# First keys' projection moved behind the sixth round of scores, its staging moved to VectorE, x1's transposes half a slot later

## The diff under test

TensorE's list: the projection of the first keys (`project(c, K0)`) goes from behind `times_v(b, 2)`, ahead of round 5's scores, to behind round 5's scores. `times_v(b, 3)` goes ahead of the first transpose of x1, and the second transpose of x1 goes from ahead of round 6's scores to behind them. The bias addition that stages K0 goes from ScalarE (ahead of its group 3 of round 4) to VectorE (ahead of its group 3 of round 5). VectorE's copy of the first x1 transpose goes from (5, 1) to (6, 0), its copy of the gate's output from (6, 1) to (6, 3), and ScalarE's copy of the second x1 transpose from (5, 3) to (6, 0). The first and the last pass, which are written apart, keep their order (`first`, `last`).

```diff
@@ TensorE, iteration(b) @@
                 scores(b, 4, False)
                 times_v(b, 2)
+
+                scores(b, 5, False)
                 project(c, K0)
-
-                scores(b, 5, False)
+                times_v(b, 3)
                 pe.wait_ge(proj_staged[K0], c + 1)
                 transpose_x1(f, 0)
-                times_v(b, 3)
+
+                scores(b, 6, False)
                 pe.wait_ge(x1T_copied[0], f + 1)
                 transpose_x1(f, 1)
-
-                scores(b, 6, False)
                 times_v(b, 4)
                 gate(f)
                 project_v(c, 0)
@@ ScalarE, iteration @@
-                        if (rnd, g) == ((5, 3) if first else (4, 3)) and not last:
+                        if (rnd, g) == (5, 3) and first:
                             stage_proj(c, K0)
-                        if (rnd, g) == (5, 3) and not first:
+                        if (rnd, g) == ((5, 3) if last else (6, 0)) and not first:
                             copy(x1T[:, 1, :], bank("x1T", 1, f), x1T_filled[1], f + 1, x1T_copied[1])
@@ VectorE @@
-            def stage_second(c, j):
+            def stage_here(c, j):
@@ VectorE, finishing(f, at, last) @@
-                if at == (5, 1):
+                if at == ((5, 1) if last else (6, 0)):
                     copy_x1T(f, 0)
-                if at == (6, 1):
+                if at == ((6, 1) if last else (6, 3)):
                     copy_logitsT(f)
@@ VectorE, iteration @@
+                        if prep and not first and (rnd, g) == (5, 3):
+                            stage_here(b + 1, K0)
                         if prep and (rnd, g) == (9, 0):
-                            stage_second(b + 1, K1)
+                            stage_here(b + 1, K1)
                         maxes(b, rnd, g)
                 if prep:
-                    stage_second(b + 1, Q1)
+                    stage_here(b + 1, Q1)
```

More of the change, by code:

```diff
@@ L1685, in copy_second_attn, with finishing @@
                 nc.vector.tensor_copy(attnT[:, 1, :], attn_ps[:]).then_inc(attn_copied[1], 1)
-            def finishing(f, at):
+            def finishing(f, at, last):
                 if at == (1, 2):
@@ L1732, in iteration @@
                         if not first:
-                            finishing(b - 1, (rnd, g))
+                            finishing(b - 1, (rnd, g), not prep)
                         if ln:
```

## What the kernel has to compute

```python
def xattn(q, k, v):                       # B=8, T=512, D=256, H=16, nd=16
    qh = (q @ w_q + b_q).reshape(B, T, H, nd).transpose(0, 2, 1, 3)
    kh = (k @ w_k + b_k).reshape(B, T, H, nd).transpose(0, 2, 1, 3)
    vh = (v @ w_v + b_v).reshape(B, T, H, nd).transpose(0, 2, 1, 3)
    score = einsum('bhqd,bhkd->bhqk', qh, kh) / sqrt(nd)
    score = where(causal, score, -inf)
    attn = softmax(score, axis=-2)
    return einsum('bhqk,bhkd->bhqd', attn, vh).transpose(0, 2, 1, 3).reshape(B, T, D) @ w_o + b_o
def ffn(x):
    chosen = argmax(einsum('bsh,eh->bse', x, gate_w), axis=-1)
    return x + einsum('bsef,bse->bsf', einsum('bsh,efh->bsef', x, expert_w), one_hot(chosen))
x = x + tanh(g_xattn) * xattn(layernorm(x), ctx, ctx)
x = x + tanh(g_ffn) * ffn(layernorm(x))
```

## Baseline

| what | before |
|---|---|
| time, median of 3 runs (lowest to highest) | 442.09 us (440.81 to 442.5) |
| profiled execution's own time | 440.7 us |
| span of its profile | 438.9 us |
| TensorE (PE) busy | 393.6 us, 90% of the span |
| VectorE (DVE) busy | 334.2 us, 76% |
| ScalarE (ACT) busy | 320.7 us, 73% |
| GpSimd (POOL) busy | 212.9 us, 49% |
| chain that ended last, shares by engine | PE 60%, issue 12%, DVE 11%, POOL 9%, DMA 3%, ACT 2% |
| granted TensorE clock, mean | 0.979 of full speed |

### One profiled run, no edit

The page is one execution under the profiler, slowest core; times in us unless marked ns, Lnnn a source line. Parts: engine busy times, 40 slices in busy tenths (PEclk is TensorE's granted clock), DMA queues, the critical chain, the costliest instruction groups (busy, mean ns, idle before and its releaser), DMA issues.

```text
span 438.9 us, 13090 instructions
## 1 busy us (share of the span) xinstructions
PE 393.6 (90%) x4094; PEld 232.4 (53%) x4094; DVE 334.2 (76%) x1062; ACT 320.7 (73%) x1150; POOL 212.9 (49%) x419
## 2 busy tenths in 40 slices
PE   3888999999999999999999999999978988959990
PEld 2454545564556455645564555455634545747870
DVE  4497889798978897889798979787979995642330
ACT  2278878797979787878787979797957797437740
POOL 5062371448245715571647165621551237675773
PEclk9999999999999999999999999999989999997996
DMA  7810231132113202230223010301030121466630
GB/s 254 265 47 4 70 94 32 52 94 53 47 54 89 65 32 59 84 96 2 62 81 97 28 39 28 96 0 24 24 97 1 40 74 42 154 222 197 193 115 26
DMA packets 41166, 34.37 MB, mean 78 GB/s; under 512 B 19718, under 2 KB 37263, under 8 KB 41136
## 3 DMA queue, kind: packets, MB, share of 16 engines
q1 hardware_dynamic: 36016, 24.10, 20.5%
q0 software_dynamic: 3456, 8.60, 5.5%
q10 hardware_dynamic: 1664, 1.32, 1.0%
HBM read 17.00 MB, written 10.57 MB: 63 GB/s over the span
## 4 chain that ended last, share of the span: by engine, by line
PE 60%; issue 12%; DVE 11%; POOL 9%; DMA 3%; ACT 2%; ACTq 1%; POOLq 0%; DVEq 0%; SPq 0%
PE scores_ps L855 14%; PE attn_ps L892 11%; PE misc_ps L747 7%; DVE neg_max L1464 6%; PE scores_ps L1032 6%; PE misc_ps L779 6%; PE misc_ps L766 5%; PE misc_ps L702 4%; POOL v_scaled L620 2%; POOL out_x L682 2%; PE scores_ps L871 2%; PE scores_ps L1014 2%; POOL x_ring L578 1%; PE scores_ps L747 1%; DMA ctx_in<-in_ctx 1%
## 5 line engine op out<-in xcount | busy, mean ns | idle before, releaser
L1178 ACT ACTIVATE probs<-scores_ps,neg_max 128x192 f32<-128x192 f32 (+7 forms) x512 | 250.5, 508 | 62.9 <-DVE neg_max L1464 57.7
L1464 DVE TENSOR_REDUCE neg_max<-scores_ps 128x1 f32<-128x192 f32 (+7 forms) x512 | 207.8, 442 | 37.5 <-PE scores_ps L871 37.0
L1178 ACT ACTIVATION_READ_ACCUMULATOR probs<-scores_ps,neg_max 128x1 f32 x512 | 108.0, 211 | 0.0
L855 PE MATMUL scores_ps<-queriesT,keys 32*128 32x512 f32 (+7 forms) x1024 | 101.9, 446 | 6.2 <-ACT probs L1178 5.1
L604 POOL TENSOR_TENSOR z_parted<-head_half,z_inv 128x16 f32<-128x16 f32 (+1 forms) x80 | 17.0, 212 | 161.5 <-DVE z_inv L1471 161.2
L892 PE MATMUL attn_ps<-probs,v_scaled 128*32 128x512 f32 (+7 forms) x1024 | 79.4, 418 | 1.4 <-POOL v_scaled L620 1.4
L855 PEld LDWEIGHTS scores_ps<-queriesT,keys 32*128 32x128 f32 x1024 | 46.7, 185 | 47.2 <-ACT probs L1178 40.2
L620 POOL TENSOR_TENSOR v_scaled<-v_rows,z_parted 128x128 f32<-128x128 f32 x128 | 49.6, 403 | 16.3 <-POOL z_parted L604 13.3
L1032 PE MATMUL scores_ps<-expertT,hT 128*128 x156 | 43.4, 404 | 2.0 <-DVE x_ring L1817 0.8
L871 PEld LDWEIGHTS scores_ps<-causal_bf,mask_rows 32*128 32x128 bf16 x640 | 22.6, 93 | 23.9 <-issue 15.3
L682 POOL DMA_INDIRECT out_x<-probs x30 | 29.4, 980 | 11.8 <-issue 6.7
(11 more groups left out here) (197 smaller groups left out, 468.1 us busy)
## 6 DMA issues: line engine op xcount, KB each, us to landing
ctx_in<-in_ctx SPq DMA_DIRECT2D x8, 512.0 KB, 3.5
probs<-regions SPq DMA_DIRECT2D x30, 130.0 KB, 2.3
x_ring<-in_x SPq DMA_DIRECT2D x7, 512.0 KB, 4.2
keys<-stage SPq DMA_DIRECT2D x112, 32.0 KB, 2.1
queriesT<-stage SPq DMA_DIRECT2D x14, 256.0 KB, 2.4
expert_rows<-in_L_ffn_expert_w SPq DMA_DIRECT2D x1, 2048.0 KB, 14.0
x_ring<-regions SPq DMA_DIRECT2D x9, 130.0 KB, 2.1
regions<-padding ACTq DMA_DIRECT2D x4, 130.0 KB
```

Source lines behind the costliest of these rows:

```text
L855: product = nc.tensor.matmul(score_columns(tiles[g] + m, queries(kb)), keys[h][rows, kb].rearrange("p s k -> p (s k)"), queriesT[h][rows, ...
L1178: nc.scalar.activation(probs[:, slot, g, 0:L], score_columns(n, L), ACT.Exp, bias=neg_max[:, slot, g:g + 1], accum_out=z_sum[:, slot, g:g ...
L1464: nc.vector.tensor_reduce(neg_max[:, blk % RING, g:g + 1], score_columns(n, queries(KEY_BLOCKS[blk % NKB])), AX_X, ALU.max, negate=True).t ...
```

## Expected

TensorE, nearly gapless, bounds the kernel. Losses of 1, 0.3 and 0.8 instead of 0.41 us against 0.7 saved were given as 1.2 us a pass, discounted to 1.1, times six: 6.5 us, so 448.5 us, between 443.5 and 452.

## Measured

Change in run time: +1.9%.

The changed kernel takes 450.3 us (median of 4 runs, 448.36 to 452.02) against 442.18 us before: ratio 1.0189, 95% interval 1.0156 to 1.0221, so it is slower, by about 1.6 to 2.2%. Its profiled execution took 448.36 us, with a span of 446.6 us against 438.9.

What follows compares the result with a forecast made beforehand.

Steps and rivals of the forecast that it cites:

- main cause: Round 5's scores: without K0 ahead, group 3 waits for round 4's group 1 exponential, ending 213.44; about 1 us of TensorE lost.
- What the change aimed at: Round 6's scores: K0's 1.99 us between rounds 5 and 6 lets the exponentials finish, saving some 0.7 us a pass.
- VectorE's staging: Before x1's first transpose: maxima, statistics and staging take 3.2 us after the scores, K0 and product about 2.9; 0.3 us lost.
- Gate's output: Ahead of the values' projection: copy behind three pairs of round 6 maxima, so projection starts 0.8 us late instead of 0.41.
- VectorE's order might catch up: Discount on the loss per pass, from 1.2 us to 1.1, as VectorE's order may catch up.
- The other side: Round 4's exponential comes in time, round 4 finishing earlier: 0.7 us a pass saved, 439 us; faster by over 0.5%: 0.1.

## Looking back

### Why the prediction was right

It forecast 448.5 us, slower, with 443.5 to 452 as the range; 450.3 us was measured. Its main cause held. The loss that it summed up was too small, 1.1 us a pass where 1.68 was measured.

**The main cause: K0's projection (that of the next batch's first keys) was not in the way, it was the work that TensorE did while it had to wait anyway.** The scores of round 5, group 3 may enter their PSUM bank only when the exponential of round 4, group 1 has read it. Before, K0's 1.9 us stood ahead of these scores and they took 1.13 us; without it they take 2.32, 1.19 us more, in five of the six passes and 0.90 more in the sixth. With K0 put back alone, its staging on VectorE moved up with it, they returned to 1.13, and the stretch around the change (on TensorE, from the product of round 2 with the values to the values' projection) fell from 11.37 to 10.54 us, 9.69 being that of before. With K0 left behind round 5's scores and both transposes of x1 put back ahead of round 6's, they stayed at 2.32. With two statistics later in VectorE's list, the first of them moved from ahead of the maximum that this exponential needs, it and the next one came 0.55 us sooner, and the stretch shortened by 0.56. The prediction worded this term as about 1 us; its own times, ready at 212.3 and done near 214.6, make it 2.3 us instead of 1.13, which is what came.

Why the whole 1.19 is lost: the bank comes free 1.20 us behind the start of these scores (217.87 against 216.67), and group 3 then takes 1.12 us by itself, about as long as all four groups together before (1.13). The four groups use 32 rows of the array each and normally run side by side: eight matmuls of 512 columns took 1.14 us, where four of the same length that use all 128 rows took 1.99. The Trainium skill, "TensorEngine Tiling (Array Packing)", Tiling Modes, says that different tiles can run matmuls in parallel; the trace agrees, with these two numbers. When group 3 comes late, its 512 columns have nothing left to overlap with, and K0, next in the list, starts when it is through (218.99, 1.12 us behind the release at 217.87). The Trainium skill, "TensorE: Matmul & The Clock Gate", Step-by-step: what each phase is for, says that matmuls stay in program order and only weight loads are pulled ahead; K0 starting behind the late group agrees with it.

**What the change aimed at came true.** The prediction gave round 6's scores a saving of some 0.7 us a pass, since K0 now lets the exponentials of round 5 finish; they fell from 1.98 to 1.30. The wait was not removed but moved one round ahead, where it is larger.

**VectorE's staging.** The prediction said that three maxima, two statistics and the staging end later than K0 and the product with the values, and lose 0.3 us; it was 0.49 from start to start, with the idle time of 0.42 in the row. The transpose started 3.40 us behind round 5's scores (222.39 - 218.99) where 3.2 was forecast.

**Gate's output, the term that was most too small.** The prediction had the values' projection start 0.8 us behind gate's end instead of 0.41, that is 0.4 lost; 0.68 was lost. The cause that it named, the copy standing behind three pairs of maxima, is what held the projection: VectorE had no idle time from the first of these maxima to the copy. Its 2.4 us for them reach up to the start of the copy (226.71, 2.43 behind the scores' end at 224.28); the copy's own 0.28 us and 0.05 until the projection starts came on top, 2.76 in all. It also left out that gate waits for ScalarE's copy of the second transpose (0.58 us), which now comes behind round 6's scores. Gate starts 0.37 later by that, but this is hidden in VectorE's time, so the idle time in front of the projection was 0.69 and not 1.06 (0.69 + 0.37). It shows when VectorE copies one place earlier: the copy then waits for gate, and only 0.29 of the 0.68 comes back.

**The sum.** As worded, the terms (1.0, 0.3 and 0.4 lost, 0.7 saved) add up to 1.0 and not to the 1.2 that it went on with; 1.2 comes out with the main term taken from its own times. It then took 1.1, because VectorE's order might catch up. Nothing caught up: the stretch grew by 1.68 and the loop by 9.8 us, where 6.5 was forecast. That the time came so near to the forecast is in part luck, because the median moved by only 8.1. Of the gap between the two profiled executions (9.8 in the loop, 7.7 in the span), 1.6 is a stretch at the lower clock that only the profile of before holds, and 0.6 lies ahead of the loop, where the first values' projection started at 48.00 instead of 48.64; why is open, since no code was changed there. Executions with the same mean granted clock differ by 9.7 (at 0.987) and 9.8 us (at 0.976).

**The other side.** That the exponential of round 4 might come in time, at 439 us (six times 0.7 would make it 438), did not happen: in the changed list it ends 2.15 us behind the start of the product of round 2, hardly other than the 2.16 of before, and the product covers 1.00. That a reordering of VectorE's list can bring it nearer was seen when the statistics were moved, though the kernel with that change still took 446.06 us.

### What to carry to other kernels

Before moving filler work out of a gap, ask what the gap would be without it: find the release that the next instruction waits for and compare its time with the work left in front. Here the two gaps ahead of rounds 5 and 6 had 2.92 and 2.17 us of filler, and moving 1.91 from one to the other saved 0.68 and cost 1.19. A copy that hands a shared PSUM bank on should stand in its engine's list near the moment when its input is ready; one place too late came out here as 0.29 us of TensorE's time a pass.

### What was not expected of the hardware

The wait that costs most has no idle time in the timeline of matmuls: after the change round 5's scores show as one row of 1.90 us without a bracket, and only the weight loads' row shows 0.64 us of idle time and its releaser. Such a bracket alone does not show a loss. This is the weight loads' row of the same scores before, where the exponential had ended at 213.44 and TensorE was busy with K0:

```profile
214.20 0.31 PEld L855 LDWEIGHTS scores_ps<-queriesT,keys 32*128 32x128 f32 x8 [0.76 <-ACT probs L1178]
```

What tells is the release against the start: 213.44 against 214.20 before, 217.82 against 216.67 after.

And groups 0 to 2 gained nothing from being early: VectorE's first maximum of round 5 starts at 219.08, behind the last mask of group 3 (218.84, 0.22 us long). The kernel's list accounts for this: the masks of all groups stand behind group 3's product, and the mask that reports a group as done stands behind group 3's first mask.
